# Expert offsets of a routed pass read into registers by one load, addresses of routed weights computed ahead of the waits

**Profile.** The page is one execution under the profiler, slowest core; times in us unless marked ns, Lnnn a source line. Parts: engine busy times, 40 slices in busy tenths (PEclk is TensorE's granted clock), DMA queues, the critical chain, the costliest instruction groups (busy, mean ns, idle before and its releaser), DMA issues.

```text
span 933.1 us, 20697 instructions
## 1 busy us (share of the span) xinstructions
PE 837.0 (90%) x6872; PEld 547.9 (59%) x6872; DVE 712.1 (76%) x1437; ACT 471.1 (50%) x884; POOL 416.7 (45%) x419
## 2 busy tenths in 40 slices
PE   1877888999659999888889999999998999999997
PEld 1366656777435777656665666655565455666664
DVE  5896556888988988736877898877988888875554
ACT  2857553688624787535776432354333543333332
POOL 3832288333776344488323852323542225422222
PEclk9999999999779999999999999999999999999999
DMA  9978546442222323949895431111111111122221
GB/s 297 376 191 191 125 142 135 115 109 54 73 89 84 71 68 92 302 113 167 203 255 182 122 91 66 63 46 55 47 46 59 47 55 41 60 64 69 69 68 68
DMA packets 123267, 106.62 MB, mean 114 GB/s; under 512 B 75672, under 2 KB 97944, under 8 KB 123168
## 3 DMA queue, kind: packets, MB, share of 16 engines
q1 hardware_dynamic: 117024, 88.51, 33.9%
q0 software_dynamic: 6144, 16.79, 6.3%
HBM read 58.98 MB, written 30.02 MB: 95 GB/s over the span
## 4 chain that ended last, share of the span: by engine, by line
PE 60%; issue 4%; DVE 3%; POOL 3%; ACT 1%; DMA 1%; POOLq 0%; DVEq 0%; ACTq 0%
PE ps L1058 27%; PE ps L1105 14%; PE ps L1033 6%; PE ps L1087 3%; PE ps L1249 2%; POOL xs_dram L748 2%; PE ps L1280 1%; PE ps L1073 1%; PE ps L1124 1%; PE ps L1269 1%; PE ps L1259 1%; PE ps L1211 1%; PE ps L1206 1%; POOL hh L720 1%; DMA back<-ys_dram,pos 1%
## 5 line engine op out<-in xcount | busy, mean ns | idle before, releaser
L720 POOL TENSOR_TENSOR hh<-hid,hh 128x512 f16<-128x512 f32 x120 | 144.8, 1210 | 253.1 <-ACT hh L827 250.1
L1319 DVE SCALAR_TENSOR_TENSOR hid<-gtanh,ps 128x512 f32<-128x512 f32 (+2 forms) x184 | 114.6, 623 | 122.2 <-ACT gtanh L806 106.4
L806 ACT ACTIVATE gtanh<-ps 128x512 f32<-128x512 f32 (+2 forms) x184 | 100.4, 546 | 201.5 <-PE ps L1058 170.0
L1058 PE MATMUL ps<-xhi,whi 128*128 128x512 f16 x480 | 184.0, 383 | 12.8 <-DVE hid L1319 5.7
L1058 PE MATMUL ps<-xlo,whi 128*128 128x512 f16 x480 | 183.9, 383 | 0.0
L1058 PE MATMUL ps<-xhi,wlo 128*128 128x512 f16 x480 | 183.9, 383 | 0.0
L1105 PE MATMUL ps<-whi,hh 128*128 128x256 f16 x960 | 174.5, 273 | 5.9 <-POOL hh L720 5.9
L1033 PE MATMUL ps<-whi,xs_sb 128*128 x992 | 127.6, 241 | 34.4 <-issue 23.8
L1333 DVE SCALAR_TENSOR_TENSOR hid<-hid,ps 128x512 f32<-128x512 f32 (+2 forms) x184 | 114.3, 621 | 31.3 <-PE ps L1058 18.5
L1105 PE MATMUL ps<-wlo,hh 128*128 128x256 f16 x480 | 130.8, 273 | 0.0
L827 ACT ACTIVATE hh<-hid 128x512 f16<-128x512 f32 x120 | 75.3, 627 | 108.1 <-DVE hid L1325 72.7
(11 more groups left out here) (205 smaller groups left out, 1492.5 us busy)
## 6 DMA issues: line engine op xcount, KB each, us to landing
ys_dram<-y_sb SPq DMA_DIRECT2D x60, 256.0 KB
xs_sb<-c_dram SPq DMA_DIRECT2D x64, 192.0 KB, 3.0
scr<-w_in SPq DMA_DIRECT2D x28, 384.0 KB, 5.0
scr<-we_in SPq DMA_DIRECT2D x32, 304.0 KB, 4.4
xs_sb<-c_dram SPq DMA_DIRECT2D x64, 128.0 KB, 2.9
xs_sb<-c_dram SPq DMA_DIRECT2D x64, 64.0 KB, 1.9
xs_dram<-y_sb SPq DMA_DIRECT2D x1, 3968.0 KB, 15.1
scr<-ws_in SPq DMA_DIRECT2D x8, 384.0 KB, 6.5
```

The lines of the kernel that those rows point to most:

```text
L720: pool.tensor_tensor(hlo[:, k, :], hid[:, k % 2, :], hhi[:, k, :], ALU.subtract).then_inc(lo_done, 1)
L806: act.activation(gtanh[:, n % 2, 0:w], ps[:, G_BANK, 0:w], ACT.Tanh, scale=0.5 / W_SCALE)\
L1058: mm = pe.matmul(ps[:, bank, :], w[:, off:off + P], a[:, kc, t0:t0 + HN], start=(i == 0), stop=(i == 3 * KC - 1))
L1319: dve.scalar_tensor_tensor(out=hid[:, k, 0:w], in0=gtanh[:, k, 0:w], scalar=1.0, in1=ps[:, G_BANK, 0:w], op0=ALU.add, op1=ALU.mult).then_i ...
```

**Timings so far.**

| what | value |
|---|---|
| median of 3 runs | 933.87 us (933.46 to 934.04) |
| profiled execution | 934.93 us, its span 933.1 us |
| TensorE matmul busy | 837.0 us (90%) |
| VectorE busy | 712.1 us (76%) |
| ScalarE busy | 471.1 us (50%) |
| GpSimd busy | 416.7 us (45%) |
| TensorE idle before routed gate and up matmuls (L1033), put down to "issue" | 34.4 us in all, 23.8 of it "issue" |
| TensorE busy, 420 to 490 us (the last routed pass) | 59.37 of 70 us |
| TensorE busy, 490 to 933 us (after the routed passes) | 435.00 of 443 us |

**Reference program.**

```
x = hidden.reshape(-1, 256)
topk_w, topk_idx = top_k(softmax(x @ gate_w.T), 4)         # then normalised to sum 1
shared = (silu(x @ sg.T) * (x @ su.T)) @ shared_down.T * sigmoid(x @ shared_gate_vec.T)
for e in range(16):
    h = silu(x @ w_gate[e].T) * (x @ w_up[e].T)            # 176 wide
    acc += (h @ w_down[e].T) * combine[:, e]
return shared + acc
```

**Change tried.** The registers become one per block of a pass (31), and one `load` fills them once per routed pass, as a piece of its own between the gate and the up stage of the unit before the pass. The two reads of each gate stage and their wait for `down_done` go. In gate, up and down stages, `lower_ap` computes all weight addresses of the stage into registers ahead of the stage's waits; the matmuls then name the same addresses. The order strings of all five engines are other ones.

```diff
         put("POOL", "l", "lo", u)
+        if u + 1 in [UNIT[r] for r in RT_PASSES]:
+            put("PE", "g", "experts", [UNIT[r] for r in RT_PASSES].index(u + 1))
         put("PE", "g", "up", u)
...
 ORDER = {
...
-            at_expert = [pe.alloc_register(f"at_expert{k}") for k in range(2 * REGS)]
-            offset = [None] * (2 * REGS)
+            at_expert = [pe.alloc_register(f"at_expert{k}") for k in range(NBLK)]
+            offset = {}
...
-                    k, slot = 2 * (n % REGS), 2 * (c % XRING)
+                    slot = 2 * (c % XRING)
                     if name == "gate":
-                        if c == 0:
-                            pe.wait_ge(eoff_ready, q_of(h, s) + 1)
-
-                        pe.wait_ge(down_done, n - REGS + 1)
                         for j in range(xs_loads(c)):
-                            pe.reg_load(at_expert[k + j], eoff[0:1, h, 2 * c + j:2 * c + j + 1])
-                            offset[k + j] = pe.snap(at_expert[k + j], min_val=(2 * c + j) // (HN // P) * EW,
-                                                        max_val=(E0 - 1) * EW)
+                            offset[n, j] = pe.snap(at_expert[2 * c + j], min_val=(2 * c + j) // (HN // P) * EW,
+                                                   max_val=(E0 - 1) * EW)
+                    part = 0 if name == "gate" else I0
+
+                    def weights(j, kc, w):
+                        return w[:, ds(offset[n, j] + (EXP0 + kc * 2 * I0 + part), I0)]
+
+                    for j in range(xs_loads(c)):
+                        for kc in range(KC):
+                            pe.lower_ap(weights(j, kc, whi))
+                            pe.lower_ap(weights(j, kc, wlo))
+                    if name == "gate":
                         if r == RT_PASSES[0] and c < E0:
                             wait_expert(min(2 * c + 1, E0 - 1))
                         pe.wait_ge(act_done, n)
                         pe.wait_ge(xs_loaded[c % XRING], 16 * xs_count(r, c))
-                        bank, part, done = G_BANK, 0, gate_ready
+                        bank, done = G_BANK, gate_ready
                     else:
                         pe.wait_ge(h_ready, n)
...
                                 mm = pe.matmul(ps[:, bank, j * I0:(j + 1) * I0], xs_sb[:, slot + j, a + kc, :],
-                                               w[:, ds(offset[k + j] + (EXP0 + kc * 2 * I0 + part), I0)],
-                                               start=(i == 0), stop=(i == 3 * KC - 1))
+                                               weights(j, kc, w), start=(i == 0), stop=(i == 3 * KC - 1))
...
+                elif name == "experts":
+                    pe.wait_ge(eoff_ready, n + 1)
+                    pe.load(at_expert, eoff[0:1, n % 2, :])
...
                     m, k = BLOCK[r] + c, n % 4
+
+                    def weights(b, w, wide, at):
+                        return w[0:wide, ds(offset[n, b] + (EXP0 + 2 * KC * I0 + at), D)]
+
+                    for b in range(xs_loads(c)):
+                        for wide, at in ((IA, 0), (P, D)):
+                            pe.lower_ap(weights(b, whi, wide, at))
+                            pe.lower_ap(weights(b, wlo, wide, at))
                     pe.wait_ge(hT_done, m + 1)
...
-                                           w[0:wide, ds(offset[2 * (n % REGS) + b] + (EXP0 + 2 * KC * I0 + at), D)],
+                                           weights(b, w, wide, at),
                                            start=(i == 0), stop=(i == 4))
```

More of the change, by code:

```diff
@@ L1024, in piece @@
                         pe.wait_ge(xs_loaded[c % XRING], 16 * xs_count(r, c))
-                        bank, part, done = G_BANK, 0, gate_ready
+                        bank, done = G_BANK, gate_ready
                     else:
                         pe.wait_ge(h_ready, n)
-                        bank, part, done = U_BANK, I0, up_ready
+                        bank, done = U_BANK, up_ready
                     for j in range(xs_loads(c)):
```

**Forecast.** TensorE was taken to bound the kernel, mostly through its instruction queue in routed passes. Of 20 us saved, 9 us came back, leaving about 11; waits would take perhaps 3. Forecast 926 us, range 914 to 937 (8 in 10).

**After the run.** Run time went up by 0.79%.

The changed kernel takes 940.2 us (median of 9 runs, 938.3 to 949.2) against 934.2 us (10 runs): a ratio of 1.0079 with a 95% interval of 1.0051 to 1.0106. It is slower by 6 us by the medians and by some 7 us by the ratio.

A forecast was written before the change was run, and what follows sets the result against it.

The forecast's parts named there:

- 33 x 0.60 = 20 us of gaps: Routed gate stages: without the short offset reads, two of 0.60 us per issue gap, about 20 us of TensorE gaps could go.
- 9 us back: Up and down stages: address operations ahead, 312 ns per two-block stage, half showing, 0.15 us for some 60 stages, cost 9 us.
- The waits for the gate's activation: Routed gates: TensorE's waits for the activation, 7.3 us before, take over perhaps 3 us of what is freed.
- The new order may add or take a few us: All engines: the new order of their work may add or take a few us.
- The part behind the routed passes should hardly move: The half of the kernel after the routed passes: its time should hardly change.
- The strongest other side: 128 up and down stages: 0.31 us shows at most, about 35 against 20 us saved; near 940 us; slower had 0.24.

**Why the prediction was wrong.**

**The main cause of the slowdown is the length of two of the four new loads of 31 registers.** The table of expert offsets has rows of 31 words, so its second row starts 124 bytes behind the first. A load of the first row took 2.8 and 3.0 us, a load of the second 7.36 and 7.35. TensorE ran out of matmuls while the long ones lasted and stood still for 4.8 and 4.9 us, and then ran for a part of the next 6 us at half clock (granted clock 0.62 and 0.75). By an estimate from the two levels of the clock that is 2 x 0.38 x 6 = 4.6 us and 2 x 0.25 x 6 = 3.0 us at half speed, of which half, 3.8 us, is lost. With the 9.7 us of standstill this makes 13.5 us. With each row padded to 32 words and no other line changed, all four loads took 2.6 to 3.0 us, and the kernel went from 940.2 to 925.0 us, 15 us less, from slower than before to 1.0% faster (0.8 to 1.2%).

**The second cause is the new order of all engines' work.** With the order strings of before put back, the changed kernel took 930.2 us instead of 940.2, and with the padded row 920.1 instead of 925.0. So the order costs 5 to 10 us; why it costs more beside the long loads stays open. The traces with the new order show single long waits of TensorE for other engines, 6.4 us for GpSimd in a shared down stage and 4.8 us for ScalarE in a routed down stage, that those with the old order don't have, and the clock falls around them (0.75 in the stretch from 50 to 60 us, 0.82 from 390 to 400). Which of the waits costs how much was not tried.

Point by point:

- *"The change takes away all but four (longer) reads, so about 33 x 0.60 = 20 us of gaps on TensorE could go."* The gaps did go: 23.8 us of "issue" (time in which TensorE waited for nothing that the profile shows) ahead of routed gates and ups became none. The step that failed is in the parenthesis: the four loads were called longer and priced at nothing. They took 2.80 + 7.36 + 3.00 + 7.35 = 20.5 us of the queue, two of them in pieces long enough to drain it. A load can't be priced as one read of 0.302 us: spread over its 31 registers it took 2.63 us / 31 = 85 ns for each from the padded second row and 7.35 us / 31 = 237 ns from the row as it was. Loads of other lengths were not run.
- *The address operations ran under the matmuls; in front of a stage half of them would show, 9 us back.* The sign was wrong. With the order of before and the padded row, the kernel took 926.0 us (four runs) with addresses among the matmuls and 920.1 us (five runs) with them ahead. They had not run wholly under the matmuls: the 24 gate and up matmuls of one unit took 2.12 us in the chain of the kernel before and 1.82 us in that of the changed one, both at full clock. And the estimate kept the count of operations of before (four pairs of 46 + 32 ns for a two-block stage); ahead of the waits they are computed together, 376 operations of 42 to 88 ns instead of 992 in the gate and up stages. The idle time of the weight loads put down to issue was 17.1 us with the addresses among the matmuls and 4.4 us with them ahead.
- *The waits for the gate's activation would take over some of what is freed, perhaps 3 us.* Right in kind, but it was another wait, and more. With the order of before and the padded row, TensorE waited 10.3 us for GpSimd at the routed transposes, where it was 2.4 us before; the wait for VectorE at the gates was 7.5 us (7.3 before). That kernel gained 14.6 us (934.7 to 920.1), although the gaps alone held 23.8 and the addresses gained as well.
- *The new order may add or take a few us.* It added 5 to 10 us.
- *The part behind the routed passes should hardly move.* After the 510th us TensorE was busy for 418.5 us, 415.0 before, with 2605 matmuls instead of 2586: a little work left over from earlier. Its waits there grew too, for VectorE at the dense gates from 2.4 to 5.8 us, and it was idle there for 11.5 us instead of 8.1. So some 3 us of the loss lie in this part.
- *The strongest other side: addresses shown in full, 940 us.* The time came out there, by another way. Its premise, a queue that runs hardly ahead of the matmuls, did not hold: when the long load began, the queue held 2.6 us of them. The rival that should have been named is a long load that blocks the queue until TensorE has nothing left.
- The 926 us foretold for the likeliest case, and the range of 914 to 937, fit the kernel with a padded row (925.0 us) rather than this one, and there in part by luck: the addresses, priced at 9 us of cost, gained where they were measured alone, and the new order, priced at a few us either way, cost some 5 us.

**What to carry to other kernels.**

A long instruction on an engine's queue is hidden only as far as the queue ahead of it holds work. Here 2.6 us of matmuls stood in the queue: loads of 2.6 us left hardly a gap, one of 7.4 us left 4.8. So many short reads can be cheaper than one long load, even where they take more time of the queue in all (124 x 0.30 = 37 us against 20.5). In the same order of work, 31 reads of 0.30 us per pass gave 932.2 us and one load per pass 940.2, but 925.0 once no load took over 3.0 us. Read a load's duration before relying on it, above all when each of its copies starts at another address, and look whether the copies have equal durations: 2.8 and 7.4 us for two rows of 31 words were the larger part of this case. And when a change brings a new static order with it, time the two apart.

**What the runs showed of the hardware.**

- Where the row of a register load lies sets how long the load takes: 31 words from a row 124 bytes behind the first took 7.34 to 7.36 us in four of four loads (two kernels), the same words at 128 bytes 2.61 to 2.65 us in six of six (three kernels). The Trainium skill, "SBUF — State Buffer", section "Operand start alignment", has a 4-byte operand start at any multiple of 4 bytes, and adds: "This is about legality, not speed". This case shows a difference in speed. Only these two distances were run, so it stays open whether the start itself matters, or a boundary that the row crosses, and which.
- TensorE worked on for 2.6 us (138.7 to 141.34 us) after its queue had begun a load, and no matmul behind the load started before it had ended, though the next ones don't use its registers. The first agrees with the Trainium skill, "Advanced Engine Details and Errata", section "Sequencer and Instruction Queues", by which the sequencer pushes engine instructions into a queue, where they wait for semaphores and resources.
- After a standstill of 4.8 us the matmuls ran at half clock at first: six took 2.72 us, where the six in front of it took 1.29. After the other, of 4.9 us, the granted clock was 0.75 over the next 6 us.
- Address operations among the matmuls were not free: the 24 gate and up matmuls of one unit took 2.12 us with them and those of another, in the changed kernel, 1.82 us without, both at full clock.
